# Attention and top-1 experts on 8 cores: the experts' rows permuted by stores to a scratch tensor and turned by VectorE

### What is the reference?

```
xn = layernorm(x)                                  # x: (8, 4096, 1024) f32
Q, K, V = xn Wq^T + bq, xn Wk^T + bk, xn Wv^T + bv
attn = softmax(Q K^T / 32) V
chosen = argmax(xn gate_w^T)                       # one of 8 experts for each row
ffn = xn + (xn expert_w[chosen]^T)
out = x + attn + ffn
```

### What does the change do?

- A gathered tile `xg` is no longer turned by TensorE. SyncE stores it to a scratch tensor `s_xg` in four DMAs that permute its rows and columns in runs of 256 elements, and loads it again in two DMAs of 1 KB pieces (`xq`). VectorE turns that in four transposes of 128 x 256 (32 x 32 blocks) straight into `xgT`. ScalarE's copy `evict_x` is gone. The host lays out the weights' rows to match.
- The gather of a tile waits for the store of the one before, and is issued up to two tiles ahead (`X_AT`).
- GpSimd's first weight gathers wait for the first store (`st_xg` 64), and so does all that follows them on GpSimd.
- The experts start one step later (C0 = R0 + 20), and MB goes from 9 to 8: block 8's row maximum, its broadcast and its row sums are VectorE's instead of TensorE's.

```diff
-MB = 9
+MB = 8
-C0 = R0 + 19
+C0 = R0 + 20
+X_AT = {half(n - 2) + 3 - min(n - 2, 12): n for n in range(2, NX)}
...
+    s_xg = nc.dram_tensor("s_xg", [NX, 128, D], BF16, kind="Internal").ap()
...
+    xq = [at(f"xq{k}", [128, 512], BF16, o) for k, o in enumerate((SB + 768, SB + 2912))]
...
@@ sync
+            def store_xg(n):
+                sy.wait_ge(ld_xg, 16 * (n + 1))
+                for k in range(4):
+                    sy.dma_start(s_xg[n].rearrange("(q t) (k f) -> k t q f", q=4, k=4)[k],
+                                 xg[32 * k:32 * k + 32, :].rearrange(
+                                     "t (q f) -> t q f", q=4)).then_inc(st_xg, 16)
+
+            def load_xq(n):
+                sy.wait_ge(st_xg, 64 * (n + 1))
+                if n == 0:
+                    sy.wait_ge(v_perm, 2)
+                if n >= 1:
+                    sy.wait_ge(v_xT, n)
+                for k in range(2):
+                    sy.dma_start(xq[k][:], s_xg[n, :, 512 * k:512 * k + 512]
+                                 ).then_inc(ld_xq, 16)
+
+            for n in range(4):
+                store_xg(n)
+                if n < 3:
+                    load_xq(n)
+            for n in range(3, NX):
+                if n + 1 < NX:
+                    store_xg(n + 1)
+                load_xq(n)
...
@@ gpsimd
             def gather_x(n):
                 if n >= 1:
-                    g.wait_ge(t_xT, n)
+                    g.wait_ge(st_xg, 64 * n)
...
-                    if h in T_AT and T_AT[h] + 1 < NX:
-                        gather_x(T_AT[h] + 1)
+                    if h in X_AT:
+                        gather_x(X_AT[h])
...
                     gather_x(0)
                     g.wait_ge(v_perm, 2)
                     g.wait_ge(cw, 16 * 32)
+                    g.wait_ge(st_xg, 64)
                     gather_w(0, 0)
                     gather_w(0, 1)
+                    gather_x(1)
                     base_stored(NT - 1)
...
@@ vector, row_sums
-                if b <= 8 or b == NB:
-                    v.wait_ge(t_l, min(b, 9))
+                if b < MB or b == NB:
+                    v.wait_ge(t_l, min(b, MB))
...
-                v.wait_ge(v_accf, b - BD)
+                v.wait_ge(v_accf, b - BD) if b > BD else v.wait_ge(p_fold, BD)
...
+            xT4 = xgT[:].rearrange("p (c g t) -> p g c t", c=8, g=4)
+
+            def turn_x(n):
+
+                v.wait_ge(ld_xq, 32 * (n + 1))
+                if n >= 1:
+                    v.wait_ge(t_H, 2 * n)
+                for k in range(4):
+                    piece = xq[k // 2][:, 256 * (k % 2):256 * (k % 2) + 256]
+                    op = v.transpose(xT4[:, k], piece.rearrange("p (c i) -> p c i", c=8))
+                op.then_inc(v_xT, 1)
...
             for c in range(-LEAD, LAST + 1):
+                for h in (2 * c, 2 * c + 1):
+                    if h in T_AT:
+                        turn_x(T_AT[h])
...
@@ scalar
-            def evict_x(n):
-                a.wait_ge(t_xT, n + 1)
-                if n >= 1:
-                    a.wait_ge(t_H, 2 * n)
-                a.copy(xgT[:], pEb[:]).then_inc(a_xT, 1)
...
@@ tensor
-            def turn_xg(n):
-                t.wait_ge(ld_xg, 16 * (n + 1))
-                t.wait_ge(a_y, 2 * n) if n else t.wait_ge(v_perm, 1)
-                for dc in range(8):
-                    tr = t.transpose(pEb[:, dc * 128:(dc + 1) * 128],
-                                     xg[:, dc * 128:(dc + 1) * 128], identb[:])
-                tr.then_inc(t_xT, 1)
-
             def expert(n, h):
                 t.wait_ge(ld_w[h], 16 * (n + 1))
-                t.wait_ge(a_xT, n + 1) if h == 0 else t.wait_ge(a_y, 2 * n + 1)
+                if h == 0:
+                    t.wait_ge(v_xT, n + 1)
+                    if n >= 1:
+                        t.wait_ge(a_y, 2 * n)
+                else:
+                    t.wait_ge(a_y, 2 * n + 1)
...
@@ host
-    ewp = ew.reshape(E, 2, 512, 8, 128).transpose(0, 4, 1, 3, 2).reshape(E * 256, 4096)
+    ewp = ew.reshape(E, 2, 512, 4, 8, 32).transpose(0, 3, 5, 1, 4, 2).reshape(E * 256, 4096)
```

More of the change, by code:

```diff
@@ L182, in build_nc @@
     M4 = at("M4", [128, 8], F32, SB + 2784)
-    X4 = at("X4", [128, 32], F32, SB + 2912)
-    cqL = at("cqL", [32, 128], F32, SB + 768)
+    X4 = at("X4", [128, 32], F32, SB + 512)
+    xq = [at(f"xq{k}", [128, 512], BF16, o) for k, o in enumerate((SB + 768, SB + 2912))]
+    cqL = at("cqL", [32, 128], F32, SB)
     linv = at("linv", [128, 2], F32, SB + 2816)
@@ L307, in build_nc @@
         ld_xg = sem("ld_xg")
-        t_xT = sem("t_xT")
-        a_xT = sem("a_xT")
+        st_xg = sem("st_xg")
+        ld_xq = sem("ld_xq")
+        v_xT = sem("v_xT")
         t_H = sem("t_H")
@@ L899, in psum @@
                 if G % 8 == 0:
-                    v.wait_ge(t_l if G <= 64 else v_l, G // 8)
+                    v.wait_ge(v_l, G // 8)
                     v.tensor_tensor(acc[:], P0, P1, op=Alu.add).then_inc(v_sum, 1)
@@ L1080, in evict_job @@
             def evict_job(h):
-                if h in T_AT:
-                    evict_x(T_AT[h])
                 if h in H0_AT:
@@ L1333, in job @@
             def job(h):
-                if h in T_AT:
-                    turn_xg(T_AT[h])
                 if h in H0_AT:
```

### What did one profiled run look like?

How to read it: one execution, slowest core, us unless ns; L and a number is a source line. 1 busy time by engine, 2 the same in 40 slices (tenths; PEclk the granted TensorE clock), 3 DMA queues, 4 the chain that set the end, 5 groups by cost and what they waited for, 6 DMA issues and landing times.

```text
span 1356.8 us, 24530 instructions; the slowest of 8 cores (1352.3 to 1356.9 us)
## 1 busy us (share of the span) xinstructions
PE 1322.0 (97%) x8612; PEld 819.1 (60%) x8750; DVE 879.6 (65%) x1378; ACT 572.7 (42%) x767; POOL 437.2 (32%) x395
## 2 busy tenths in 40 slices
PE   6999999999999999999999999999999999999997
PEld 2455444467666666666666666666666666666653
DVE  3798688767787887878878643645454444545363
ACT  4666243434443444444443243434343343434342
POOL 1011000002543545435452424333432433333431
PEclk9999999999999999999999999999999999999999
DMA  9998668852487767677562244474646465663546
GB/s 213 282 258 182 165 194 222 250 186 79 109 158 169 136 138 169 122 183 127 140 142 36 74 75 100 98 146 80 138 73 139 79 141 86 124 133 63 79 66 129
DMA packets 59051, 185.99 MB, mean 137 GB/s; under 512 B 15569, under 2 KB 15953, under 8 KB 56338
## 3 DMA queue, kind: packets, MB, share of 16 engines
q0 software_dynamic: 28768, 86.29, 39.0%
q1 hardware_dynamic: 25984, 83.40, 18.8%
q10 hardware_dynamic: 4178, 14.72, 3.1%
HBM read 202.70 MB, written 87.29 MB: 214 GB/s over the span
## 4 chain that ended last, share of the span: by engine, by line
PE 91%; DMA 3%; DVE 2%; issue 1%; ACT 1%; DVEq 1%; ACTq 0%; POOL 0%; SPq 0%; POOLq 0%
PE pS L1260 30%; PE pO L1277 30%; PE pE L1328 9%; PE pO L1241 5%; PE pO L1159 4%; PE pS L1241 3%; PE pS L1159 2%; PE pO L1217 2%; PE pO L1260 1%; PE pE L1320 1%; DMA Wv<-wvT 1%; DMA xin<-x 1%; DMA fin<-out 1%; PE pS L1217 1%; PE pE L1150 1%
## 5 line engine op out<-in xcount | busy, mean ns | idle before, releaser
L1277 PE MATMUL pO<-V,ring 128*128 128x512 bf16 x1917 | 462.0, 379 | 8.3 <-ACT stag L1096 2.5
L1260 PE MATMUL pS<-Qb,xnT 128*128 128x256 bf16 x3840 | 458.3, 273 | 0.2 <-DVE run L701 0.2
L1260 PEld LDWEIGHTS pS<-Qb,xnT 128*128 128x128 bf16 x3840 | 374.9, 98 | 90.5 <-issue 0.4
L701 DVE TENSOR_TENSOR run<-run,pS 128x512 f32<-128x512 f32 x225 | 154.7, 688 | 321.8 <-ACT ring L1115 314.3
L1115 ACT COPY ring<-pS 128x512 f32<-128x512 f32 x240 | 140.4, 585 | 461.7 <-PE pS L1260 430.6
L1277 PEld LDWEIGHTS pO<-V,ring 128*128 128x128 bf16 x2016 | 195.6, 98 | 198.9 <-issue 6.5
L623 DVE SCALAR_TENSOR_TENSOR dump<-px,nmean,G 128x1024 uint8<-128x1024 f32 x192 | 252.6, 1316 | 26.0 <-DMA px<-x 6.4
L775 DVE TENSOR_TENSOR ring<-ring,pM 128x1024 f32<-128x1024 f32 x128 | 155.3, 1215 | 2.5 <-issue 2.4
L515 POOL DMA_INDIRECT We<-s_W,widx x78 | 86.2, 1105 | 214.4 <-PE pE L1328 144.3
L1127 ACT ACTIVATE ring<-ring,cst_s 128x1024 bf16<-128x1024 f32 x128 | 147.5, 1153 | 2.7 <-DVE ring L775 2.7
L1328 PE MATMUL pE<-We,xgT 128*128 128x512 bf16 x604 | 143.1, 379 | 1.1
(11 more groups left out here) (159 smaller groups left out, 1001.5 us busy)
## 6 DMA issues: line engine op xcount, KB each, us to landing
px<-x SPq DMA_DIRECT2D x64, 512.0 KB, 5.6
xin<-x SPq DMA_DIRECT2D x32, 512.0 KB, 6.5
s_W<-ewp POOLq DMA_DIRECT2D x32, 512.0 KB, 8.8
out<-px SPq DMA_DIRECT2D x32, 512.0 KB, 6.8
out<-stag POOLq DMA_DIRECT2D x30, 512.0 KB, 7.1
s_xnb<-xnb SPq DMA_DIRECT2D x32, 256.0 KB, 5.5
s_Q<-Qst ACTq DMA_DIRECT2D x14, 512.0 KB, 7.3
Qb<-s_Q ACTq DMA_DIRECT2D x14, 512.0 KB, 4.0
```

Source lines behind the costliest of these rows:

```text
L701: v.tensor_tensor(rn, rn, ps, op=Alu.max).then_inc(v_max, 1)
L1260: mm = t.matmul(out, xnT4[:, 2 * k + kt, dc, :], rows[:, dc, :], start=(dc == 0), stop=(dc == 7))
L1277: mm = t.matmul(pO[q][:, h * 512:(h + 1) * 512], ptile(c, kt, q), V3[:, 2 * k + kt, h * 512:(h + 1) * 512], start=(k + kt == 0), stop=(k = ...
```

### How long did it take before?

| | |
|---|---|
| time, median of 3 | 1361.11 us (1360.5 to 1363.06) |
| profiled execution | 1358.46 us |
| its span, slowest core | 1356.9 us (cores 1352.3 to 1356.9) |
| TensorE busy, share of the span | 1322.0 us, 97% |
| VectorE / ScalarE / GpSimd busy | 65% / 42% / 32% |
| granted TensorE clock, mean of each core | 0.998 to 1.0 |
| busy from 780 to 1000 us (220 us): PE, DVE, ACT, POOL | 220.00, 102.56, 89.74, 80.20 us |
| busy share of the DMA engines, 780 to 1325 us | 0.46 to 0.54 |
| gather of one xg tile, issue to landing (median) | 5.1 us |
| store of 256 KB by SyncE (s_xnb), issue to landing | 5.5 us |

### What was predicted before the run?

TensorE, always busy at full clock from 780 to 1000 us, was taken as the bound. Transposes -17.5, block 8's work -1, start +2.5 and end +1.5 gave -14.5 us, about 1346.5 us, range 1341 to 1354.

### Did it help?

Run time stayed within half a per cent, up by 0.45%.

| | before | after |
|---|---|---|
| time, median | 1360.88 us | 1368.78 us (6 runs, 1364.77 the lowest) |
| ratio, 95% interval | | 1.0045 [1.0029, 1.0061] |
| profiled execution / its span | 1358.46 / 1356.9 us | 1365.28 / 1363.7 us |
| spans of the 8 cores in it | 1352.3 to 1356.9 us | 1351.1 to 1363.7 us |
| mean granted TensorE clock of each core | 0.998 to 1.0 | 0.994 to 0.996 |

The change makes the kernel slower, by 0.3 to 0.6%: little, but the interval is clear of 1. In some executions, of the kernel before too, the cores of one die run at a lower clock and take much longer; all ratios and means leave those cores out.

The account below looks back on a forecast made before the run.

Parts of the forecast that it names:

- The clock was priced at nothing: From 780 to 1000 us, TensorE was taken as always busy at the full granted clock; no term for a lower clock.
- The sum: Whole kernel: -17.5 - 1 + 2.5 + 1.5 = -14.5 us, so about 1346.5 us.
- Removing eight transposes saves 0.45 us a tile, 17.5 us in all: On TensorE, a tile's transposes cost 0.45 us, not 0.61; removing them over 39 tiles gives 17.5 us.
- VectorE hides the transposes: Four added transposes, some 1.8 us a tile, 70 us in all, nearly all hidden in VectorE's 256 us of idling.
- The start costs 2 to 3 us: Near 786 us, GpSimd's fold and first weights come about 10 us later, making TensorE wait 2 to 3 us.
- The end costs 1.5 us: At the end, the experts finish one step, 1.7 us, later against the last products, losing some 1.5 us.
- The trip through HBM "has up to two tiles' time": Each tile's way through HBM, three DMAs of about 5 us each, has up to two tiles' time; a tile comes each 14 us.
- The traffic was priced at nothing: The sum has no term for the added HBM traffic, three DMAs of about 5 us each per tile.
- The rival that was named: Each tile's load lands late behind weight gathers; scores wait some 0.5 us a tile beyond savings, about 1366 us; slower 0.05.

### Why was the prediction wrong?

The forecast was 1346.5 us, 14.5 us faster, with 5% on slower; the kernel took 1368.8 us against 1360.9.

**The main cause.** The work that left TensorE did leave it, and more than its worth came back as waits of TensorE for data brought by DMA, at a few places, and as products slowed by the clock behind these waits. Two of the places are accidents of order. SyncE's queue, which stores the gathered rows of a tile to HBM and loads them back, had the store of tile 4 ahead of the load of tile 3: on four cores TensorE idled 5 to 7 us near 831 us, and on the slowest its half clock behind that cost 2.2 us more. And moving the experts by one step let one add of the attention's output fall between the last scatters on GpSimd, with the last tile's weights behind it: TensorE waited 3.5 to 4.8 us on every core. With the load of tile 3 put ahead of the store of tile 4, the add put behind the last scatter and all else left as changed, the kernel took 1358.0 us, ratio to before 0.9978 [0.9966, 0.9991], while the change as made has 1.0045 [1.0029, 1.0061].

On the slowest core of either profile the account closes, as an estimate: TensorE's waits from 780 us on are 18.2 us against 1.3 before, and the lowered clock lengthens its products by 7.2 us, so 24 us came back against the 18.5 that left. With 1.0 us more for the last load that is 6.6 us; its span grew by 6.8.

**The clock was priced at nothing: wrong.** The sum took every wait at its own length. In the profile after the change the granted clock fell to 0.50 in 22 places on the 8 cores, behind waits of 2.0 to 6.9 us, the forecast ones at the start among them on five cores; in the profile before, nowhere in that part. This is an estimated 4.0 to 7.2 us a core. The Trainium skill describes that fall: in TensorE: Matmul & The Clock Gate, Part 1, the clock has two levels and is low unless the array's activity releases it. This trace agrees: on the slowest core 1.00 up to the wait near 831 us, 0.50 from 835 to 840 us, 0.89 from 840 to 845, 1.00 from 845 to 850.

**Removing eight transposes saves 0.45 us a tile, 17.5 us in all: right.** With the trip through HBM left out, the stretch from value product 124 to 236, in which most of the experts' tiles are multiplied, took 513.5 us, against 527.2 us in the kernel before with the experts one step later: 13.7 us less. It holds 36 of the 39 tiles (36 x 0.45 = 16.2 us) and the 1 us of block 8's maximum and sums, and lost some 2 us to waits, most of them for VectorE; 1 to 2 us are not accounted for.

**VectorE hides the transposes: nearly right.** They took 1.4 us a tile (forecast at most 1.8) and its idle time shrank from 256 to 186 us. What shows, in the kernel without the trip, are 1.2 us for block 8's maximum and 1.5 us more before the last `stag`, where row sums stand behind a tile's transposes; behind the latter the clock fell on six of 8 cores.

**The start costs 2 to 3 us: right for the waits, without the clock.** GpSimd's fold moved from 775.9 to 785.1 us, and TensorE waits 2.2 to 3.6 us there (2.5 us on the slowest core). On five of the 8 cores the granted clock fell to half behind that.

**The end costs 1.5 us: too small.** The final adds waited 1.0 us more for their load, as reasoned; but the step that failed is that I shifted the experts by a step and followed only the load of the last rows. I didn't ask where on GpSimd the conditional output add would now fall. The shift alone, on the kernel before, made TensorE wait 1.6 to 3.0 us for weights on every core and took 1364.4 against 1361.2 us, ratio 1.0014 [0.9997, 1.0031]; taking the add out of that place gave the changed kernel about 3.5 us back.

**The trip through HBM "has up to two tiles' time": the step that failed most.** That is nearly true of a tile in the steady state, but not of the first ones. They are brought one behind the other (gather, store, next gather), and SyncE's queue, which runs ahead for the stores, held a load that could have gone. With tile 3 loaded ahead of the store of tile 4, the wait was on none of 16 profiled cores above 2.2 us, where it had been 4.4 to 6.9 us on 9 of 16, and the mean core was 3.2 us faster. I had priced each DMA and not the order of the queue that issues them. The price was low too: tile 3's gather took 5.7 us, its store 8.4 and its load 6.4, against about 5 us each.

**The traffic was priced at nothing: wrong.** With the trip made but its data read by nobody, the mean core span was 1349.1 us, and 1344.9 without it: 4.2 us for 33,698 more packets and 20.5 MB, which come out as waits for expert weights on 7 of 8 cores. A part of the 4.2 us is not traffic but GpSimd's waiting for stores, which three of the 14 longer waits lead back to. With the data waited for as well (1351.1 us) it is 1 to 2 us more. The Trainium skill has a rule that fits, in DMA: Bandwidth & Descriptors, Queues, rings and completion order: each DMA engine takes turns, packet by packet, between the queues that have work for it. By that rule SyncE's small packets would hold up GpSimd's weight gathers although they stand in another queue. The busy share of the DMA engines (0.65 with the trip, 0.51 without) and the waits agree with it; no run here shows the taking of turns itself, or separates the number of packets from their bytes.

**The mean moved little, the slowest core much.** The mean core went only from 1356.5 to 1357.9 us, but the slowest of 8 from 1360.2 to 1365.8 us, and the spread between the cores from 7 to 17 us. Before, all cores did the same in the stretch to within 0.1 us; after, it takes 517.8 to 528.2 us, as the late loads hit some cores and not others. Which cores they hit is not fixed by the data alone: the slowest core was number 2 in three of the five executions and another in the other two, and the wait near 831 us was on cores 0, 2, 6 and 7 in one profile and on 1, 2, 4, 5 and 7 in that of the kernel with only the output add moved; what decides it is open. The sum was that of an average core and the time is that of the worst, which is some 4 us of the miss.

**The rival that was named** (every tile's load late by a little, 1366 us) came near the number by luck, and missed the way: on the slowest core VectorE waited 12.2 us in all for loaded rows, and 11.6 us of that at one tile.

Added up by the mean span, from the changed kernel down: 6.8 us for the two orders, 1 to 2 for waiting on the trip's data, 4.2 for its traffic and what waiting was left with it. The kernel that is left then, with VectorE's transposes and no trip, stands 10.5 us under the one before (1344.9 against 1355.4 us), of the 14.5 us that were forecast.

### What carries over to other kernels?

When a transfer is put between two engines, write out the order of every queue that issues it for the first few items: a queue that runs ahead with stores holds back a load that is ready. When a block of work is shifted against another, list again what each rule such as "two steps after the last scatter" does on every queue, the end above all. And where TensorE is never idle, price a wait above its own length: here waits of 2.3 to 6.1 us on the slowest core each cost another 1.6 to 2.2 us at half clock. On several cores the worst one is billed, so a saving spread over 39 tiles can be lost at a few places.

### What did the runs show of the hardware?

- Behind 6.1 us of idling, the granted clock of TensorE was 0.50 from 835 to 840 us; the 8 matmuls after it took 3.57 us against 1.89.
- The length of a wait alone does not say whether the clock falls. On the slowest core it fell behind 2.4 us at 926 us (3.56 us for the 8 matmuls after it), while on core 3 it stayed at 1.00 behind 2.4 us at 991 us. In the kernel before with only the shift by a step, it fell behind one of eight waits of 1.6 to 3.0 us (2.9 us, core 6). In the changed kernel with only the add moved, it stayed at 1.00 behind 3.5 us at 789 us on core 4.
- VectorE's transpose of 128 x 256 bf16 in 32 x 32 blocks, from SBUF to SBUF, took 0.41 us, hardly less than the 0.46 us of the same shape in f32 into PSUM.
- A store of 256 KB in four DMAs with runs of 512 bytes: tile 3's took 8.4 us from the first issue to the last landing beside weight gathers, tile 0's 5.2 us (772.8 to 778.0).
